# ScalarE's square root of the next group's variances ahead of the copies of queries and keys

## What was changed

In ScalarE's list of a step, `norm_roots(n + 1)` stands right after the copy `hT`, ahead of the copies `qT` (queries), `kT` (keys) and `h2T`. Before, it stood behind all three. Its wait for the variances goes with it. In the last steps, where there is no group for the attention, it stands ahead of `h2T`.

```diff
                     act.wait_ge(S["hT_ps"], f + 1)
                     at_least(act, S["v_ps"], f)
                     act.activation(hT[:], bank[0][:], ACT.Copy).then_inc(S["hT_ready"], 1)
+                if normed(n + 1):
+                    norm_roots(n + 1)
+                if has(f):
                     act.wait_ge(S["qk_ps"], f + 1)
                     at_least(act, S["o_ps"], f - 1)
                     q = bank[1][0:MEM, :].rearrange("p (c t b) -> p c t b", c=BC, t=TI)
...
                     act.wait_ge(S["h2T_ps"], m + 1)
                     at_least(act, S["lg_ps"], m)
                     act.activation(h2T[:], bank[5][:], ACT.Copy).then_inc(S["h2T_ready"], 1)
-                if normed(n + 1):
-                    norm_roots(n + 1)
                 if has(f):
                     act.wait_ge(S["v_ps"], f + 1)
```

## The program it belongs to

```python
h = _layernorm(x) * (1 + ca) + sa          # (x - mean) / sqrt(var + eps)
q, k, v = h @ Wq.T, h @ Wk.T, h @ Wv.T
# scan over time: r_t = q_t @ M.T ;  M = 0.99 * M + v_t.T @ k_t / b
x = x + ga * (r @ Wo.T * sigmoid(gate))
h = _layernorm(x) * (1 + cb) + sb          # into the router and the experts
x = x + gb * _L0_ffn_ref(h, ...)
```

## Baseline

| what | value |
|---|---|
| median of 3 runs | 621.39 us (620.72 to 622.53) |
| span of the profiled execution | 619.0 us |
| PE busy | 469.3 us (76%) |
| DVE busy | 465.1 us (75%) |
| ACT busy | 379.2 us (61%) |
| POOL busy | 322.5 us (52%) |
| square root of the variances, L428 | 18 times, median 292 ns |

### Its profile

How to read it: one execution, slowest core, us unless ns; L and a number is a source line. 1 busy time by engine, 2 the same in 40 slices (tenths; PEclk the granted TensorE clock), 3 DMA queues, 4 the chain that set the end, 5 groups by cost and what they waited for, 6 DMA issues and landing times.

```text
span 619.0 us, 11419 instructions
## 1 busy us (share of the span) xinstructions
PE 469.3 (76%) x3079; PEld 388.3 (63%) x3079; DVE 465.1 (75%) x1443; ACT 379.2 (61%) x879; POOL 322.5 (52%) x329
## 2 busy tenths in 40 slices
PE   3696696698988989882079999999999999970000
PEld 1354463555655656572069999999999999970000
DVE  3667657677677676656069999999999999951996
ACT  3245532444444444433049999999999999971640
POOL 0002358677555555556605656655655656882443
PEclk9988866888788787875569999999999999995555
DMA  7202131022112111111422222222223222216994
GB/s 191 85 18 62 42 120 39 28 66 63 56 54 63 55 41 35 37 40 52 107 70 58 79 84 78 81 84 74 79 69 94 69 77 75 83 35 163 294 256 102
DMA packets 68586, 50.38 MB, mean 81 GB/s; under 512 B 8570, under 2 KB 62118, under 8 KB 68529
## 3 DMA queue, kind: packets, MB, share of 16 engines
q1 hardware_dynamic: 57984, 31.97, 19.9%
q0 software_dynamic: 8640, 17.06, 8.2%
q10 hardware_dynamic: 1904, 0.68, 0.5%
HBM read 27.22 MB, written 23.37 MB: 82 GB/s over the span
## 4 chain that ended last, share of the span: by engine, by line
ACT 20%; issue 12%; PE 8%; DVE 7%; POOL 3%; DMA 2%; DVEq 0%; POOLq 0%; SPq 0%; ACTq 0%
ACT stage L515 14%; ACT att L526 4%; DVE stage L829 3%; DVE rows L829 2%; ACT hn L533 2%; PE bank L1005 2%; POOL routed L393 2%; PE bank L1009 1%; DMA stage<-y_rows 1%; POOL y_rows L404 1%; DVE stage L833 1%; PE kv L992 1%; DVE rows L833 1%; PE kv L994 1%; PE kv L993 1%
## 5 line engine op out<-in xcount | busy, mean ns | idle before, releaser
L404 POOL DMA_INDIRECT y_rows<-hn,rows x142 | 149.5, 1053 | 104.8 <-ACT hn L533 80.8
L393 POOL DMA_INDIRECT routed<-rows,pos x128 | 128.0, 1000 | 78.7 <-issue 41.7
L798 DVE TENSOR_TENSOR gl<-stage,gh 128x1024 fp32r<-128x1024 f32 x71 | 86.5, 1219 | 4.4 <-ACT gh L520 4.3
L1005 PE MATMUL bank<-gh,W2s 128*128 128x256 f32 x568 | 79.7, 282 | 1.2 <-ACT hn L533 1.2
L520 ACT ACTIVATE gh<-stage 128x1024 fp32r<-128x1024 f32 x71 | 75.4, 1062 | 2.2
L1005 PEld LDWEIGHTS bank<-gh,W2s 128*128 128x128 f32 x568 | 73.1, 188 | 1.4 <-issue 1.4
L452 ACT ACTIVATE hT<-bank 128x512 f32<-128x512 f32 x16 | 9.6, 597 | 102.9 <-PE bank L859 102.9
L515 ACT ACTIVATE stage<-kv,bs 128x256 f32<-128x256 f32 x144 | 56.7, 476 | 23.2 <-PE kv L994 23.0
L791 DVE CAST W2s<-W2hl 128x1024 fp32r x71 | 49.3, 694 | 10.1 <-PE bank L1009 1.2
L515 ACT ACTIVATE stage<-bank,bs 128x256 f32<-128x256 f32 x140 | 55.2, 477 | 0.8 <-PE bank L994 0.3
L808 DVE CAST W1s<-W1hl 128x1024 fp32r x71 | 48.5, 683 | 0.6 <-issue 0.6
(11 more groups left out here) (171 smaller groups left out, 1189.0 us busy)
## 6 DMA issues: line engine op xcount, KB each, us to landing
rows<-routed SPq DMA_DIRECT2D x71, 132.0 KB
X<-in_L_attn_x SPq DMA_DIRECT2D x64, 64.0 KB, 3.0
stage<-y_rows SPq DMA_DIRECT2D x8, 512.0 KB, 5.9
rows<-y_rows SPq DMA_DIRECT2D x8, 512.0 KB, 6.7
out<-X SPq DMA_DIRECT2D x32, 128.0 KB, 2.7
y_rows<-hn,rows POOLq DMA_INDIRECT x142
stage<-in_L_ffn_W SPq DMA_DIRECT2D x2, 1024.0 KB, 6.0
routed<-rows,pos POOLq DMA_INDIRECT x128, 2.3
```

The source lines that it names most:

```text
L393: pool.indirect_dma_start(routed, bass.IndirectOffsetOnAxis(pos[:, n % RB, k * BC + j:k * BC + j + 1], 0), rows[:, n % RB, k, j, :], None) ...
L404: pool.indirect_dma_start(y_rows, bass.IndirectOffsetOnAxis(tin[:, j.place, h, D:D + 1].bitcast(I32), 0), ysb[:, j.place % YSLOTS, h, :], ...
L798: dve.tensor_tensor(gl[:, b, :], g[:, b, :], gh[:, b, :].bitcast(F32), ALU.subtract).then_inc(S["gl_ready"], 1)
L1005: pe.matmul(y, W2s[:, b, f, i * D:(i + 1) * D], gh[:, b, f * TR:(f + 1) * TR], start=(f == 0 and i == 0), stop=False)
```

## Expected

No engine was taken as full in the attention stage; a ring of waits through TensorE, ScalarE and VectorE sets each group's time. Terms of 2.0, 0.6 and 0.5 us sum to +3.1, giving 624.5 us, 80% range 620.8 to 627.6.

## Measured

New time over old: 1.0105, so slower.

The changed kernel took 628.79 us (median of 9 runs, 625.62 to 631.21) beside 620.73 us for the kernel before (619.79 to 625.47). The ratio is 1.0105, 95% interval 1.0074 to 1.0137: slower by 4.6 to 8.5 us, most likely by 6.5 (the two medians alone are 8.1 us apart). The profiled execution of the changed kernel took 630.16 us, somewhat above its median; its span is 628.3 us, 9.3 us longer than the 619.0 us of before.

The account below looks back on a forecast made before the run.

Parts of the forecast that it names:

- A chance shift of TensorE's clock: Rival explanation in the follow-ups: any small shift of ScalarE's copies changes by luck where TensorE's clock falls; no chance given.
- That earlier scales shorten nothing: Attention stage: VectorE waits about 2 us for the root, but its next work waits for TensorE's logits and scores anyway.
- That the root would delay the copies, and the copies the logits: Attention stage: queries', keys' and router's copies come 0.33 us later, and logits, scores and masking move by as much.
- That the variances come 0.11 us after the queries, in all plain groups: ScalarE, ahead of the queries' copy: variances done at 67.39, copy released at 67.28, so 0.11 us more waiting.
- That groups in which TensorE runs slower and the logits do not wait lose nothing: Attention stage, about four groups: the copy ends before the logits' matmuls begin, so slack swallows the delay; cost nothing.
- That the four groups held up by GpSimd's split of the weights lose 0.14 us each: Attention stage: the weights' split on GpSimd holds VectorE up, so only some 0.14 us each gets through, 0.6 us together.
- That the step after the last group costs 0.5 us: After the attention groups: the router's copy now waits behind the root, which waited 1.13 us for variances; some 0.5 us.
- six plain groups: Attention groups whose logits had been waiting for the router's copy, so the 0.33 us delay passes through; 2.0 us together.
- The way named for ending not slower: Shifted waits change where TensorE's clock falls, giving 621.3 us; chance within 0.3% was 0.27, faster by over 0.3% 0.10.
- the long form of the ring: Attention stage: a 1.6 us longer form of the cycle of waits among TensorE, ScalarE and VectorE that some groups show.

## Review

### Why the prediction was right in direction and short in size

**Main cause.** The change made the kernel slower by 1.05% (about 6.5 us) because ScalarE now waits for the next group's variances before it copies queries, keys and the router's transposed rows, and TensorE's logits wait for the last of these copies. The wait alone, with the square root left where it was, cost 0.70%; the root's 0.2 us on the copies' path, with no wait, cost 0.42%; the same root at the new place with nothing to wait for cost 0.06% (interval -0.29% to +0.40%). When VectorE delivered part of the variances earlier, the new order took 623.52 us and the old one 622.89, ratios of 1.0018 and 1.0020 to the kernel before.

A chance shift of TensorE's clock does not explain it by itself. Among runs with a mean granted clock of 0.816 to 0.823 over the span, twelve of the kernel before took 622.4 to 625.2 us and four of the changed kernel 627.7 to 629.5; the eight with the wait alone took 624.2 to 628.3, and all ten with the earlier variances in the new order 622.0 to 624.4. The changed kernel's best run, at a clock of 0.837, took 625.6 us.

The Trainium skill (Perfetto Trace Analysis, Sequencer Loop) describes an engine's instructions as pushed into its queue, where they wait for semaphores. The trace agrees for ScalarE: in a group whose queries were finished 1.45 us ahead of VectorE's variances, it sat idle 2.62 us until the variances and only then took the root and the queries' copy.

**That earlier scales shorten nothing: right.** VectorE received the root earlier (idle before its reciprocal 0.37 us in place of about 2.1), then stood 1.98 us until the logits came. It had been waiting in one place and now waits in another.

**That the root would delay the copies, and the copies the logits: right, and to the size in groups whose queries ran at TensorE's lower clock.** Forecast was 0.33 us. Measured: the router's copy ended 4.93 us after the start of the copy `hT` in place of 4.63. The parts alone were 0.11 us for the wait and 0.19 us for the root. That the whole group then takes so much longer isn't shown: group 6, with its copies 0.3 us later, took 14.11 us in place of 14.08, and groups 10 and 14 became 0.4 to 0.5 us shorter; the clock rose and fell at other places in the two profiles.

**That the variances come 0.11 us after the queries, in all plain groups: the step that failed.** It was read from one group in which TensorE ran the queries at its lower clock, 1.97 us long. Where it ran them at the full clock (1.07 us), they were done 1.72 us after `hT`, and the variances only 3.17 us after it, no sooner than in a group at the lower clock (2.72). There the wait is 1.45 us and the whole delay 1.65 us. The kernel before already had such a group, and the forecast left it out. It grew from 19.42 to 20.88 us. In the changed kernel's profile three groups in which the variances came 0.45 to 1.46 us after the queries (groups 1, 2 and 7) grew by 6.8 of the 8.9 us that had been lost by the last group; of the two others of this kind (0.56 and 0.43 us), group 11 grew by 0.3 us and group 15 not at all. Not all of the 6.8 us is the wait: of group 7's 4.6 us, 3.1 stand against the same group, at the same clocks to begin with, of the kernel with a spare root that waited for nothing; the rest is a clock pattern that this group had also without the wait.

**That groups in which TensorE runs slower and the logits do not wait lose nothing: right for that form, but the groups did not keep it.** The two groups of this form after the change took 16.10 and 16.09 us, three before 16.09 to 16.19. Only one group had it in both kernels (group 8). Group 12 came into it and grew by 1.6 us without a wait of the logits.

**That the four groups held up by GpSimd's split of the weights lose 0.14 us each: too small.** Three of them grew by 0.30 to 0.52 us, and the fourth is the group that grew from 19.42 to 20.88: 2.6 us in place of 0.6. ScalarE's copy of the values came as much later in the three (0.29 to 0.52 us), and the copy from which the split starts stands behind it.

**That the step after the last group costs 0.5 us: the number fits, the cause isn't settled.** In the profile some 0.65 us arose there: from the first of GpSimd's last three batches of scatters to the last scatter it took 33.65 us in place of 33.00, with GpSimd waiting 3.39 us for positions that the later router's copy delays. But TensorE's transposes of this step were late as well, a pause of 1.85 us between two scatters became 0.41, and with the wait alone ahead of that copy it took 32.97 us.

The forecast sum was +3.1 us (2.0 for six plain groups, 0.6 for the split, 0.5 for the last step); the measured 6.5 (4.6 to 8.5) is about twice that, and the median of 628.79 us lies 1.2 us above the end of the range (620.8 to 627.6). The way named for ending not slower, that two groups fewer run the long form of the ring, did not happen: of groups 6 to 14, four took 16 us or more after the change and three before, and the changed kernel's mean granted clock was lower in its profile (0.815 against 0.833).

What stays open is how the 6.5 us of a usual run divide between waits and matmuls that ran at the lower clock because they came late. In group 7 it is 1.64 and 1.5 us; the pattern of the clock differs from run to run, and runs of the unchanged kernel alone spread from 618.8 to 625.5 us.

### What to carry to other kernels

An instruction that is moved up in an engine's list takes its waits along: compare the time at which its input is ready with the time at which the work it passes could start, and do that in every kind of group that the trace shows, at both of TensorE's clock levels, not in one. A wait that looks long on an engine (here VectorE's 2 us for the root) is worth removing only if what that engine does next isn't waiting for something else. If an early place is wanted, make the input early first. The Trainium skill (Perfetto Trace Analysis, Optimization Strategy) advises to make the blocking dependency start or finish sooner, and the run with earlier variances agrees in that most of the change's cost was gone (ratio 1.0018, interval 0.9990 to 1.0045), though it gained nothing over the kernel before.

### What was not expected of the hardware

The wait grew where TensorE ran faster. At full clock its queries come 0.9 us sooner (1.07 in place of 1.97 us), the copies then stand behind VectorE, and TensorE idles 2.04 us in place of 0.39 before the logits. A square root of 128 x 8 values has a record of 0.30 us, but moves the next ScalarE instruction by 0.2 us, since neighbouring records overlap by about 0.1.
